# Transposing the normalised activations by DMA instead of on TensorE

### What does this kernel compute?

```python
x = x + layernorm(attn(layernorm(x)))      # attn: in_proj 2048->96, conv, selective scan, out_proj 96->2048
x = x + layernorm(ffn(layernorm(x)))
...
def ffn(x):                                # hidden 2048, 8192 shared, 1024 routed
    comb_w = sum(softmax(top_k(x @ router.T, 2)))
    shared = (silu(x @ sh_gate.T) * (x @ sh_up.T)) @ sh_down.T
    routed = (silu(x @ r_gate.T) * (x @ r_up.T)) @ r_down.T * comb_w
    return shared + routed
```

### What was edited?

The sixteen transposes on TensorE, the ScalarE copy of each tile, the identity matrix and its load are taken out. SyncE issues one transposing transfer from `zt` to `z4T` for each tile, in its queue just before the store of that tile's `x2`. Two semaphores, one for each `zt` buffer, count the transfers; units 0 and 19 wait for them, and so does VectorE before it writes a `zt` buffer again.

```diff
 def pe_program(e):
-        def turn(tt):
-            q = 1 if tt < 4 else 3
-            e.wait_ge(v_z, tt + 1)
...
-            for k in range(KC):
-                m = e.transpose(slotT[q][:, 128 * k:128 * k + 128], zt[tt % 2][:, 128 * k:128 * k + 128],
-                                identbf[:])
-            m.then_inc(p_zT, 1)
...
             if n == 0:
-                e.wait_ge(a_zT, 4)
+                e.wait_ge(d_zT, 32)
+                e.wait_ge(d_zU, 32)
+                e.wait_ge(v_V, 4)
+                e.wait_ge(a_C, 1)
...
             if n == 19:
-                e.wait_ge(a_zT, 8)
+                e.wait_ge(d_zT, 64)
+                e.wait_ge(d_zU, 64)
+                e.wait_ge(v_mr, 16)
...
 def act_program(e):
-        def turned(tt):
...
-            e.activation(z4T[g].rearrange("p (k t) -> p k t", t=512)[:, :, 128 * (tt % 4):128 * (tt % 4) + 128],
-                         slotT[1 if g == 0 else 3].rearrange("p (k t) -> p k t", t=128),
-                         AF.Copy).then_inc(a_zT, 1)
...
 def z_of(tt):          # VectorE
             if tt >= 2:
-                e.wait_ge(p_zT, tt - 1)
+                e.wait_ge((d_zT, d_zU)[tt % 2], 16 * (tt // 2))
...
 def sp_program(e):
+        def turn(tt):
+            g = tt // 4
+            e.wait_ge(v_z, tt + 1)
+            if tt == 0:
+                e.wait_ge(p_sq, 16)
+            elif tt == 4:
+                e.wait_ge(p_y, 24)
+                e.wait_ge(v_st, 48)
+            e.dma_start_transpose(
+                out=z4T[g].rearrange("p (k t) -> p k t", t=512)[:, :, 128 * (tt % 4):128 * (tt % 4) + 128],
+                in_=zt[tt % 2][:]).then_inc((d_zT, d_zU)[tt % 2], 16)
...
         for tt in range(4):
+            turn(tt)
             e.wait_ge(v_x2, tt + 1)
             e.dma_start(out=x2_st[tt], in_=mrA[tt][:]).then_inc(d_x2s[tt % 2], 16)
...
             if tt == 4:
                 e.dma_start(out=xtB[0][:], in_=xtok[7]).then_inc(d_xtB[0], 16)
+            turn(tt)
             e.dma_start(out=x2_st[tt], in_=mrB[tt - 4][:]).then_inc(d_x2s[tt % 2], 16)
```

More of the change, by code:

```diff
@@ L58, in _host_shared @@
     g["selR"] = selR
-    g["ident"] = np.eye(128, dtype=np.float32)
     g["cconsts"] = np.repeat(np.array([[1e-5, 1.0 / 2048.0, -1.0 / 2048.0, -0.5,
@@ L125, in build_program @@
     selR_h = din("selR", (128, 12 * 96))
-    ident_h = din("ident", (128, 128))
     cconsts_h = din("cconsts", (128, 7))
@@ L241, in build_program @@
     junk = putq("s_junk", (128, 2048), BF16)
-    identbf = putq("s_identb", (128, 128), BF16)
     routerTbf = putq("s_routerTb", (128, 128), BF16)
@@ L304, in build_program @@
         sem(n) for n in ("p_op", "v_mr", "a_q3", "v_s3", "v_v3", "a_r3", "v_nsh", "v_x2")]
-    a_q4, v_s4, v_v4, a_r4, a_b4, v_z, p_zT, a_zT = [
-        sem(n) for n in ("a_q4", "v_s4", "v_v4", "a_r4", "a_b4", "v_z", "p_zT", "a_zT")]
+    a_q4, v_s4, v_v4, a_r4, a_b4, v_z, d_zT, d_zU = [
+        sem(n) for n in ("a_q4", "v_s4", "v_v4", "a_r4", "a_b4", "v_z", "d_zT", "d_zU")]
     a_fe, a_fl, a_fs, v_fg = [sem(n) for n in ("a_fe", "a_fl", "a_fs", "v_fg")]
@@ L501, in out_half @@
             if i == 0:
-                e.wait_ge(k_late, 48)
+                e.wait_ge(k_late, 32)
                 e.wait_ge(v_y, 1)
@@ L633, in pe_program @@
             ip_part(3, 2 * i + 1)
-        turn(0)
         out_half(3, 1)
-        turn(1)
-        turn(2)
         r1(1)
-        turn(3)
         def between(k, i):
@@ L686, in pe_program @@
                 out_half(4 + (v - 1) // 2, (v - 1) % 2)
-        turn(4)
         gu_open(1, 0, 0)
@@ L691, in pe_program @@
         gu_mm(1, 0, 0, 1, 0, KC)
-        turn(5)
         gu(1, 1, 0)
-        turn(6)
         gu(1, 2, 0)
-        turn(7)
         for p in range(1, NP):
@@ L939, in act_program @@
             r3(i)
-            if i == 2:
-                turned(0)
             sq3(i + 1, 0)
@@ L946, in act_program @@
         r3(3)
-        turned(1)
         stat1(3)
@@ L950, in act_program @@
         r4(3)
-        turned(2)
         stat2(3)
-        turned(3)
         sig_a(2)
@@ L1022, in act_program @@
         sq3(7, 0)
-        turned(4)
         sq4(6)
@@ L1029, in act_program @@
         silu_c(8)
-        turned(5)
         r3(7)
@@ L1036, in act_program @@
         r4(7)
-        turned(6)
         silu_a(10, 18)
@@ L1040, in act_program @@
         silu_c(10)
-        turned(7)
         def shift(tt, b):
@@ L1273, in h_out @@
             if n == NEX:
-                e.wait_ge(p_zT, NTT)
+                e.wait_ge(d_zT, 64)
+                e.wait_ge(d_zU, 64)
             e.tensor_mul(hk, s[:, 512:1024], gb[:]).then_inc(v_ev, 1)
@@ L1594, in pool_program @@
         load_x(1)
-        for dst, src in [(outTbf, outT_h), (identbf, ident_h), (routerTbf, routerT_h)]:
+        for dst, src in [(outTbf, outT_h), (routerTbf, routerT_h)]:
             e.dma_start(out=dst, in_=src).then_inc(k_late, 16)
```

### Where does the old version spend its time?

How to read it: one execution, slowest core, us unless ns; L and a number is a source line. 1 busy time by engine, 2 the same in 40 slices (tenths; PEclk the granted TensorE clock), 3 DMA queues, 4 the chain that set the end, 5 groups by cost and what they waited for, 6 DMA issues and landing times.

```text
span 1752.7 us, 19683 instructions; the slowest of 8 cores (1743.1 to 1752.7 us)
## 1 busy us (share of the span) xinstructions
PE 1647.0 (94%) x7648; PEld 748.6 (43%) x7648; DVE 506.0 (29%) x686; ACT 287.5 (16%) x454; POOL 98.3 (6%) x156
## 2 busy tenths in 40 slices
PE   5586999899999999999999999999999999999976
PEld 3133434344444444444444444444444444444432
DVE  3776787201310230022013211310130122102225
ACT  0457634400010000000000000000000000000314
POOL 2030130000000000000000000000000000000000
PEclk9687999999999999999999999999999999999988
DMA  9936686643344345325433444353325425543675
GB/s 150 194 94 151 138 145 123 146 92 73 57 89 80 65 73 96 73 49 104 86 75 64 81 75 81 61 96 72 73 54 105 82 49 106 110 78 57 105 193 216
DMA packets 24186, 171.32 MB, mean 98 GB/s; under 512 B 4448, under 2 KB 4576, under 8 KB 7328
## 3 DMA queue, kind: packets, MB, share of 16 engines
q0 software_dynamic: 17632, 135.01, 43.2%
q1 hardware_dynamic: 6464, 35.05, 5.7%
HBM read 288.28 MB, written 16.78 MB: 174 GB/s over the span
## 4 chain that ended last, share of the span: by engine, by line
PE 87%; DVE 3%; DMA 3%; issue 3%; ACT 2%; POOL 0%; DVEq 0%; ACTq 0%; SPq 0%; POOLq 0%
PE big L549 54%; PE big L570 27%; PE big L495 1%; DMA out<-s_x2eA 1%; DMA s_xtB<-xtok 1%; PE big L407 1%; DVE s_xs L1193 1%; PE big L399 1%; DMA s_o<-ones 1%; PE big L418 1%; PE big L473 1%; PE big L484 0%; DVE s_dBu L1184 0%; ACT s_z4T L854 0%; DMA s_x2eA<-x_stash 0%
## 5 line engine op out<-in xcount | busy, mean ns | idle before, releaser
L549 PE MATMUL big<-s_z4T,s_gubuf 128*128 128x512 bf16 x4608 | 1008.1, 381 | 5.7 <-ACT s_z4T L854 5.7
L549 PEld LDWEIGHTS big<-s_z4T,s_gubuf 128*128 128x128 bf16 x4608 | 451.3, 98 | 555.8 <-issue 20.5
L570 PE MATMUL big<-s_wdbuf,s_h 128*128 128x512 bf16 x2304 | 503.6, 381 | 9.0 <-DVE s_h L1275 9.0
L570 PEld LDWEIGHTS big<-s_wdbuf,s_h 128*128 128x128 bf16 x2304 | 226.2, 98 | 285.2 <-issue 16.0
L1275 DVE TENSOR_TENSOR s_h<-big,s_gs 128x512 bf16<-128x512 f32 x136 | 94.1, 692 | 824.6 <-PE big L549 801.2
L1056 ACT ACTIVATE s_gs<-big 128x512 bf16<-128x512 f32 x133 | 79.3, 597 | 1193.8 <-PE big L549 1193.7
L1300 DVE TENSOR_TENSOR s_facc<-big,s_facc 128x1024 f32<-128x1024 f32 x96 | 117.5, 1224 | 217.6 <-PE big L570 217.6
L1559 POOL DMA_DIRECT2D s_gubuf<-Wgu x80 | 42.5, 533 | 957.2 <-PE big L549 946.9
L1193 DVE TENSOR_TENSOR_SCAN s_xs<-s_dA,s_state,s_dBu 128x512 f32<-128x512 f32 x36 | 47.6, 1322 | 8.1 <-DVE s_dBu L1184 7.2
L813 ACT ACTIVATE s_dA<-big,s_A 128x512 f32<-128x512 f32 x48 | 32.9, 685 | 45.2 <-PE big L473 29.9
L1562 POOL DMA_DIRECT2D s_wdbuf<-Wdn x20 | 10.8, 538 | 490.5 <-PE big L570 467.5
(11 more groups left out here) (190 smaller groups left out, 526.5 us busy)
## 6 DMA issues: line engine op xcount, KB each, us to landing
s_gubuf<-Wgu POOLq DMA_DIRECT2D x80, 1024.0 KB, 8.5
s_wdbuf<-Wdn POOLq DMA_DIRECT2D x20, 2048.0 KB, 15.3
s_xcb<-xTc POOLq DMA_DIRECT2D x16, 512.0 KB, 20.8
x_stash<-s_mrA SPq DMA_DIRECT2D x6, 1024.0 KB, 14.5
s_xtA<-xtok SPq DMA_DIRECT2D x4, 1024.0 KB, 11.6
s_xtB<-xtok SPq DMA_DIRECT2D x4, 1024.0 KB, 7.8
s_x2eA<-x_stash SPq DMA_DIRECT2D x4, 1024.0 KB, 6.6
out<-s_x2eA SPq DMA_DIRECT2D x4, 1024.0 KB, 7.1
```

Of the source, the lines that this page charges most:

```text
L549: m = e.matmul(slot[q_of(n)][:, 512 * up:512 * up + 512], gubuf[L % NGR][:, 2048 * up + 128 * kk:2048 * up + 128 * kk + 128], z4T[g][:, 51 ...
L570: m = e.matmul(slot[q_of(n)][:, 512 * b:512 * b + 512], h_sb[g][:, 512 * k + 128 * (tt % 4):512 * k + 128 * (tt % 4) + 128], wdbuf[G % 2][ ...
```

### How fast was the old version?

| | before |
|---|---|
| time, median of 3 (lowest to highest) | 1752.3 us (1749.84 to 1753.16) |
| the profiled execution: time / span of its slowest core | 1754.24 us / 1752.7 us |
| TensorE matmuls, busy | 1647.0 us (94%) |
| VectorE / ScalarE / GpSimd busy | 506.0 / 287.5 / 98.3 us |
| the 128 transposes (L526), busy; mean of one | 10.9 us; 252 ns |
| idle of TensorE just before them | 15.1 us |
| the copies into `z4T` (L854): 8, of one | 1.86 to 1.88 us |
| gate and up products (L549) / down products (L570), busy | 1008.1 / 503.6 us |
| chain that ended last | PE 87%, DVE 3%, DMA 3%, issue 3%, ACT 2% |

### What was expected?

TensorE was taken to bound the kernel, with only each group's tile handover changing: two last transfers of 11 us less 9.2 us removed give +13 us, 1765 us, range 1752 to 1810.

### Faster or slower?

Change in run time: +1.1%.

The changed kernel takes 1772.06 us (1770.20 to 1773.88, 4 runs) against 1752.69 us (4 runs): ratio 1.0111, 95% interval 1.0096 to 1.0125. It is slower by 19.4 us.

What follows compares the result with a forecast made beforehand.

Steps and rivals of the forecast that it cites:

- the direction: Whole kernel: slower, chance 0.78, against within 0.2% at 0.15 and faster at 0.07.
- what was removed: Both groups' handovers: removing transposes and copies saves 9.2 us (4.44 and 4.80); the other six tiles' work lies in TensorE waits.
- the handover of the last tile: Each group's last transfer, in the SP queue behind a 1 MB store with busy DMA engines: taken as 11 us, twice.
- the chain VectorE, ScalarE, VectorE: Normalisation that makes each group's last tile: keeps its own pace, so nothing but the handover is changed.
- the 13 that were forecast: Net loss over both groups' handovers: 2 x 11 - 9.2 = +13 us.
- a tail in which a transfer takes 20 us: Two z buffers and the single queue make tiles follow one another; loss several times that, hence the range is longer above.
- a transposing write may run below the copy rate: Each tile's 0.5 MB transfer: possibly slower than the 3.9 to 7.3 us it would take at the plain copy's rate.

### Why the direction was right and the size too small

**The main cause.** The transfers are in flight together with weight loads that GpSimd issues at those moments (three of 2 MB, one of 1 MB), which slow them, and each group's products wait until its last tile has landed. With only those loads delayed, and the transposing transfers left in place, the kernel took 1753.02 us, 1.0009 of the kernel before, where the changed kernel took 1772.06 us, 1.0111 (19.4 us more than before). The kernel before with the same loads delayed took 1751.16 us, 0.9995, so the loads' place alone explains nothing. The changed kernel's cores agree: on the four where the first of group 1's 2 MB loads had landed by the time tile 4's transfer was issued (to within 0.1 us), the tile landed in 4.4 to 4.7 us; on the four where it was still under way, in 12.7 to 27.4 us. How the loads slow the transfers isn't shown.

**Right: what was removed.** The prediction held that the sixteen transposes and the copy of a tile were worth only their place in the handover, 4.4 us in group 0 and 4.8 in group 1, since TensorE waited for these tiles anyway. With the four loads delayed, TensorE and ScalarE were busy for 1637.5 and 273.2 us, before for 1647.0 and 287.5, and still the time was that of before (ratio 1.0009): a transfer then needs 4.4 us from issue to landing, and the handovers were 5.5 to 6.9 and 4.7 to 5.0 us.

**Right on the slowest core, in part by luck: the handover of the last tile.** The prediction took 11 us for each group's last tile, on the ground that it stands behind a 1 MB store in the SP queue while loads keep the engines busy. The slowest core shows 10.4 and 9.7 us: a wait of 3.2 and 3.0 us in the queue, then 6.6 and 6.5 us from issue to landing. The ground was right too: with the stores issued behind the transfers, the handovers fell to 4.9 to 5.3 and 4.6 us, and four of the eight cores ended at the level of before (1744.5 to 1751.7 us) with the loads where they were; on the other four tiles 4 and 5 then took 30 to 58 us, and the kernel 1783.35. But the 11 us was a choice between prices of other copies, and in group 1 the other seven cores took 5.4 to 8.5 us.

**Wrong: that the chain VectorE, ScalarE, VectorE which makes the last tile keeps its own pace, so that only the two handovers change.** This was true before, with 18.4 us from tile 0's normalisation to tile 3's on every core. After, VectorE needs the `zt` buffer that a late transfer still reads, and waited for transfers three times, 14.6 us in all on the slowest core. The sum for that core (core 5), before against after (1750.0 to 1768.7 us, +18.7): tile 0 starts 0.9 us earlier, tile 0 to tile 3 takes 3.1 more, the first handover 6.0 more, unit 0 to unit 19 takes 14.1 more (4.9 of it the second handover, 9.2 in the tiles made late), and the rest of the kernel 3.7 less. The two handovers are 10.9 us, near the 13 that were forecast; the 12.3 us of tiles made late had no term in the sum, and that is why the size came out too small. The prediction named this way only as a tail in which a transfer takes 20 us, and it came true on this core, with transfers of 27.4 and 32.1 us. On the other seven cores group 1's tiles kept their pace, and only group 0's were late, by 0.7 to 3.1 us.

**Half right: that a transposing write may run below the copy rate.** At best it doesn't: 0.5 MB landed in 4.3 us with the loads delayed, a plain copy of the same pieces in 4.2 at its fastest. The Trainium skill, page "Advanced Engine Details and Errata", section "X-Bar Transpose (TRN2)", has transposing transfers as fast as regular ones, and these runs agree with it for undisturbed transfers. Beside the loads the plain copy lost 0.71% (0.42 to 1.01) and the transposing one 1.11% (0.96 to 1.25), so it may cost more there; the intervals overlap a little, and it isn't shown.

**Another queue is no shelter.** The loads come from GpSimd's queue and the transfers from SyncE's, and tile 5's hold on the latter went from 2.0 to 2.1 us without loads to 15 to 30 us with them. The Trainium skill, page "DMA: Bandwidth & Descriptors", section "Issuing engines are not separate DMA queues", says that transfers started by different engines run on the same 16 DMA engines and interleave; these runs agree in that the loads of one queue slow the transfers of the other.

What stays open: why traffic collapses on some cores and not on others, why four of the eight cores lose only a few us, and which of the four loads costs most. Of the 3.7 us that the rest of the slowest core gained, about 1.8 are the clock, by an estimate: TensorE's granted clock there was 0.9913 before and 0.9926 after, over 1420.7 and 1417.1 us; the other half is open. Loads of another size, or without the cast from float32, beside the transfers were not tried.

### What carries over to other kernels?

A transfer that replaces engine work on a dependency path has to be priced with the bulk loads that are under way at that very moment, not by its own bytes: here 4.4 us alone became 7.3 us at the median and 32 us at the worst on the slowest core. Move the prefetches off that stretch before judging such a change, and then expect no more than the handover that the engines had (here 4.4 to 4.9 us, and with the loads delayed the transfers' own was 4.7 to 6.9, so nothing was won). With few buffers and one in-order queue, a late transfer delays the tiles behind it, so look at the worst transfer of the slowest core rather than at the median.

### What did the runs show of the hardware?

With a transposing transfer and weight loads pending together, the 16 engines' traffic on a core can stay at 10 to 80 GB/s for 15 to 35 us, with everything late: in the kernel with its stores moved behind the transfers a 2 MB load took 48 and 49 us on two such cores, and 14 to 20 us on the four cores without a long fall. It was seen on one of 8 cores of the changed kernel's profiled execution and on four of that one's. With plain copies, and the stores between them, it was seen on none of 8; against one of 8 that doesn't show that it belongs to the transposing. The cause wasn't found.

The issue of a transfer can hold its queue for long: the same instruction held the SP queue for 1.3 to 3.4 us without those loads, for about 5 us in the changed kernel when it came within 1 us of the store ahead, and there for 8 to 10 us (tile 0) and 15 to 30 us (tile 5) beside the loads. A plain copy beside the loads mostly held it for 0.6 us, but the store behind it then for up to 20.9 us.
